# PSUM in attention: paired banks for the row maxima, two banks for the scores

## The chip, the cores and the metric

The kernel runs on one core of a Trainium2 chip. The metric is the time of one execution on the device in microseconds; the median of three runs before the change is 591.74 us (586.51 to 595.52).

## The reference

A cross-attention layer and a routed feed-forward layer, on 4 batches of 512 tokens with 256 features (float32). Cut to what matters here:

```python
kp = ctx @ Wk.T + bk ; qp = layernorm(x) @ Wq.T + bq      # 16 heads of 16 features
att = softmax(einsum('bhqd,bhkd->bhqk', qh, kh) / 4)      # over 512 keys
y = einsum('bhqk,bhkd->bhqd', att, vh)
x = x + (y @ Wc.T + bc)
# then: layernorm, router (top 4 of 32 experts), experts, a shared expert; x = x + out
```

## The kernel before

**Three stages.** A prelude loads and projects the first batch. Attention follows. Then come the shared expert, the 96 tiles of routed tokens, and the sums. The change touches attention alone; the later stages use the same PSUM tiles again under other names.

**Units.** Attention is cut into 256 units. A unit is one head and one tile of 128 queries or keys. 16 units (4 tiles by 4 heads) form a group, 16 groups make the four batches. For each unit TensorE runs two bf16 matmuls of 512 columns. The *maximum matmul* (L679) puts one unit's scores with queries on the partitions into `m_bank`, and VectorE takes the negated maximum over the keys (L1260) into a column of `mx`. The *score matmul* (L667) computes scores with keys on the partitions and subtracts the maximum through three extra rows of the operand; ScalarE takes the exponential of its bank (L881) into a ring of 8 buffers. For every four units TensorE multiplies the exponentials with the values (L693, fp32, called the *value matmuls* below).

**Order.** Every engine walks the same list of slots, each its own program in its own order. In slot s TensorE issues the score matmul of unit s, then the maximum matmul of unit s + 25, then, where s mod 4 is 2, the value matmuls of the quad of units that ends at s - 3, then any *stage* put in that slot (projections of the next batch, transposes, output projection, router; all through the one bank `misc`). So a quad on TensorE is: score, maximum, four times over, then value matmuls. VectorE takes the maximum of unit s + 25, then a part of `split_maxima` if due, then its share of the stages of slot s - 1, statistics, and one step of the routing. TensorE issues in order, so a matmul that waits holds up all behind it.

**Bank rings.** There are 8 banks: three for the scores, three for the maxima, `o_bank` and `misc`. A score matmul waits until the exponential of the unit three before is done (`exp_done`); a maximum matmul waits until the maximum of the unit three before is taken (`m_done`).

**The way of the maxima.** When a group's 16 maxima are there, VectorE splits them into three bf16 parts (L1123 to L1129) around the first two maxima of the next group, and transposes them (L1132). SyncE then writes them with four transfers (L512) into the operand of the score matmuls. The first score matmul of the group (unit 16g) waits for these transfers (`shift`); the transpose sits nine to eight slots ahead of it, behind the maximum of unit 16g + 17.

Of the kernel before, what the change touches and what calls it, by code (L numbers as in the profile page):

```python
# [26 lines left out]
ALU = mybir.AluOpType  # L27
ACT = mybir.ActivationFunctionType
AX = mybir.AxisListType
# [5 lines left out]
P = 128  # L35
B, T, D = 4, 512, 256
# [18 lines left out]
GH = 4  # L55
# [3 lines left out]
ALL = GROUPS * UNITS  # L59
AHEAD = 25  # L60
LAG = 3
S_BANKS, M_BANKS = 3, 3
P_RING = 8

UNROLL = 4
# [107 lines left out]
def norm_gap(which, b):  # L173

    return int(which == 2 or b >= 2)
# [7 lines left out]
def unit(n):  # L183

    g, u = divmod(n, UNITS)
    t, j = divmod(u, GH)
    return g, g // BG, g % BG * GH + j, t, j


def build(nc, x, ctxn, ctxT, wkT, wqT, wcT, bk, bq, bc, rwT, rb, sgT, suT, sdT, wall, out):  # L190
# [4 lines left out]
    with ExitStack() as ctx:  # L195
        def sb(name, shape, dt=F32):
            return ctx.enter_context(nc.sbuf_tensor(name, shape, dt))

        def ps(name, shape, dt=F32):
            return ctx.enter_context(nc.psum_tensor(name, shape, dt))  # L200

        def sem(name):
            return ctx.enter_context(nc.semaphore(name))
# [61 lines left out]
        mx = sb("mx", [P, 2, UNITS])  # L265
# [46 lines left out]
        both = sb("both", [P, 2, 2, TOPK])  # L312
        dest_k = [sb(f"dest_k{i}", [P, 1], I32) for i in range(UNROLL)]

        s_bank = [ps(f"s_bank{i}", [P, T]) for i in range(S_BANKS)]
        m_bank = [ps(f"m_bank{i}", [P, T]) for i in range(M_BANKS)]
        o_bank = [ps("o_bank", [P, T]), m_bank[2]]
        misc = ps("misc", [P, T])

# [19 lines left out]
        m_full = sem("m_full")  # L339
        m_done = sem("m_done")  # L340
# [58 lines left out]
        def slots():  # L399
            return range(FIRST_SLOT, LAST_SLOT + 1)  # L400
# [5 lines left out]
        def split_projection(eng, link, b, name, c):  # L406

            n = projection_no(b, name, c)
            eng.wait_ge(misc_free, through(name, b, c))
            eng.wait_ge(full_rdy, n + 1)  # L410
            if n:
                eng.wait_ge(split, n)
            f, p = full[n % 2], part[n % 2]
            link(eng.tensor_tensor(rest[:, :], f[:, :], p[:, 0, :], ALU.subtract))  # L414
            link(eng.tensor_copy(p[:, 1, :], rest[:, :]))
            eng.tensor_tensor(p[:, 2, :], rest[:, :], p[:, 1, :], ALU.subtract).then_inc(split, 1)
# [685 lines left out]
        def _(dve):  # L1102
# [12 lines left out]
            def split_maxima(g, step):  # L1115

                m = mx[:, g % 2, :].rearrange("p (t j) -> p t j", t=QT)
                r = mres[:, :].rearrange("p (t j) -> p t j", t=QT)
                if step == 0:
                    dve.wait_ge(m_done, UNITS * (g + 1))  # L1120
                    if g:
                        dve.wait_ge(msp, g)
                    link(dve.tensor_copy(msparts[0], m))  # L1123
                elif step == 1:
                    link(dve.tensor_tensor(r, m, msparts[0], ALU.subtract))
                elif step == 2:
                    link(dve.tensor_copy(msparts[1], r))
                else:
                    link(dve.tensor_tensor(msparts[2], r, msparts[1], ALU.subtract))  # L1129
                    if g:  # L1130
                        dve.wait_ge(shift[(g - 1) % 2], 16 * QUARTERS * ((g - 1) // 2 + 1))
                    dve.transpose(mturn[:, :].rearrange("p (q t) -> p t q", t=QT), msplit[:, :, :]).then_inc(msp, 1)  # L1132
# [10 lines left out]
            def norm_statistics(which, b, t):  # L1143

                no = NORM_NO[(which, b)]
                if t == 0:
                    if which == 1:
                        dve.wait_ge(ld_x[b], 16)
                    else:
                        dve.wait_ge(misc_free, through("WC", b, 1))  # L1150
                last = dve.bn_stats(stats[:, t, :], xres[:, b * QT + t, :])
                if t == QT - 1:
                    link(last)
                    if no >= 2:
                        dve.wait_ge(scaled, no - 1)
                    for i in range(QT):
                        last = dve.bn_aggr(mv[:, i, :], stats[:, i, :])  # L1157
                    last.then_inc(var1, 1)
                    if which == 1 and b == 0:
                        norm_scaling(which, b)  # L1160

            def stage(name, *arg):

                if name == "YT":
                    g, = arg
                    dve.wait_ge(misc_full, through(name, *arg))
                    o = misc[:, :].rearrange("p (t j m) -> p t j m", t=QT, j=GH)
                    link(dve.reciprocal(den[:, :, :], o[:, :, :, HD]))
                    gg = g % BG
                    dve.tensor_tensor(y[:, :, gg * GH * HD:(gg + 1) * GH * HD].rearrange("p t (j d) -> p t j d", j=GH),  # L1170
                                      o[:, :, :, 0:HD], den[:, :, :].unsqueeze(3).to_broadcast([P, QT, GH, HD]), ALU.mult)\
                        .then_inc(misc_free, 1)
                elif name == "WC":
                    b, half = arg
                    dve.wait_ge(misc_full, through(name, *arg))
                    dve.wait_ge(resid, b + 1)
                    r = xres[:, b * QT + 2 * half:b * QT + 2 * half + 2, :]
                    dve.tensor_tensor(r, misc[:, :].rearrange("p (t n) -> p t n", t=2), r, ALU.add).then_inc(misc_free, 1)
                elif name == "LG":
                    b = arg[0]  # L1180
                    dve.wait_ge(misc_full, through(name, *arg))
                    dve.tensor_tensor(logits[:, :, :], misc[:, 0:QT * E].rearrange("p (t e) -> p t e", t=QT),
                                      rb_s[:, :].unsqueeze(1).to_broadcast([P, QT, E]), ALU.add).then_inc(misc_free, 1)
                elif name == "RK":
                    b = arg[0]
                    dve.wait_ge(misc_full, through(name, *arg))
                    dve.tensor_tensor(pos[:, :, :], misc[:, 0:QT * E].rearrange("p (t e) -> p t e", t=QT),
                                      region_e[:, :].unsqueeze(1).to_broadcast([P, QT, E]), ALU.add).then_inc(misc_free, 1)

            def route_sub(b):  # L1190

                dve.wait_ge(misc_free, through("LG", b, 0))
                lg, st = logits[:, :, :], rstat[:, :]
                link(dve.tensor_reduce(st, lg, AX.X, ALU.max))
                dve.tensor_tensor(lg, lg, st.unsqueeze(2).to_broadcast([P, QT, E]), ALU.subtract).then_inc(r_sub, 1)
# [57 lines left out]
            for s in slots():  # L1253
                n = s + AHEAD
                if 0 <= n < ALL:
                    g, b, h, t, j = unit(n)
                    if n % UNITS == 0 and g >= 2:
                        dve.wait_ge(msp, g - 1)
                    dve.wait_ge(m_full, n + 1)
                    dve.tensor_reduce(mx[:, g % 2, t * GH + j:t * GH + j + 1], m_bank[n % M_BANKS][:, :], AX.X, ALU.max,  # L1260
                                      negate=True).then_inc(m_done, 1)
                g, u = divmod(n - UNITS, UNITS)
                if 0 <= g < GROUPS and u < 2:
                    split_maxima(g, 2 * u)
                    split_maxima(g, 2 * u + 1)
                for st in STAGES_AT.get(s - 1, ()):
                    stage(*st)
                    if st[0] in ("K", "Q") and st[1] == 0:
                        split_projection(dve, link, 0, st[0], st[2])
                for (which, b), slot in NORM_SLOTS.items():  # L1270
                    for t in range(QT):
                        if s == slot + t // 2 * norm_gap(which, b):
                            norm_statistics(which, b, t)
                for b, slot in ROUTE_SLOT.items():
                    if s == slot + 1:
                        route_sub(b)
                    for step in range(ROUTE_STEPS):
                        if s == slot + 4 + step:
                            route(b, step)
                    for step in range(PLACE_STEPS):  # L1280
                        if s == slot + 15 + step:
                            place(b, step)
# [152 lines left out]
```

## Time and profile before

| | |
|---|---|
| median of three runs | 591.74 us (586.51 to 595.52) |
| the profiled execution: time, span | 591.25 us, 589.5 us |
| TensorE busy | 518.2 us, 88% |
| VectorE busy | 385.9 us, 65% |
| ScalarE busy | 311.5 us, 53% |
| GpSimd busy | 288.2 us, 49% |

The time of an execution is about 1.8 us over its span, the stretch from the first to the last instruction. A busy TensorE is not TensorE at its peak: a matmul's entry holds its way through the array, so two matmuls that follow each other every 0.22 us have entries of 0.38 us.

### The profile page before, as it was taken

What the parts mean: (1) busy time and instruction counts of PE and PEld (TensorE: products, weight loads), DVE (VectorE), ACT (ScalarE), POOL (GpSimd) and SP (SyncE); (2) the same over time, 40 slices, a digit from 0 to 9 for tenths busy, and PEclk for the clock granted to TensorE, in tenths of its full rate; (3) what the DMA queues carried; (4) which work ended last, traced back from release to release, by engine and by line L of the source; (5) the groups of instructions that cost most, each with busy time, mean ns of one, the idle gap of its engine ahead of it and who ended that gap; (6) DMA issues with size and microseconds to landing.
All of it is one profiled execution on the core that took longest, in us unless ns stands there. A gap on an engine that the chain in (4) does not pass through costs nothing. (4 is left out here: it accounts for less than half of the span.)

```text
span 589.5 us, 11274 instructions
## 1 busy us (share of the span) xinstructions
PE 518.2 (88%) x2811; PEld 300.5 (51%) x2812; DVE 385.9 (65%) x1240; ACT 311.5 (53%) x641; POOL 288.2 (49%) x385
## 2 busy tenths in 40 slices
PE   2667899998999889989989898989999999999980
PEld 0222223333434233423423565549999999998650
DVE  2547697768978779789765138236666666665386
ACT  1222566575565555646677122127777777777100
POOL 4626441160813482604261057716777777777352
PEclk9968799998999899989999999989999999999996
DMA  8475262026400168101101994955555556554692
GB/s 235 158 226 168 89 154 55 29 90 171 107 2 29 54 199 244 58 1 58 38 31 56 425 412 160 302 183 148 173 173 173 168 169 182 169 174 140 251 412 78
DMA packets 60233, 90.58 MB, mean 154 GB/s; under 512 B 8390, under 2 KB 50982, under 8 KB 59686
## 3 DMA queue, kind: packets, MB, share of 16 engines
q1 hardware_dynamic: 50214, 66.69, 37.1%
q0 software_dynamic: 7680, 21.37, 10.1%
q10 hardware_dynamic: 2304, 2.10, 1.0%
q8 instruction: 16, 0.26, 0.2%
q14 instruction: 19, 0.16, 0.1%
HBM read 55.56 MB, written 34.28 MB: 152 GB/s over the span
## 5 line engine op out<-in xcount | busy, mean ns | idle before, releaser
L1260 DVE TENSOR_REDUCE mx<-m_bank 128x1 f32<-128x512 f32 x256 | 164.1, 681 | 55.1 <-PE m_bank L679 54.2
L881 ACT ACTIVATE weights<-s_bank 128x512 f32<-128x512 f32 x256 | 141.6, 603 | 89.2 <-PE s_bank L667 88.4
L679 PE MATMUL m_bank<-weights 96*128 96x512 bf16 x256 | 102.3, 406 | 19.3 <-DVE mx L1260 14.1
L1085 POOL DMA_INDIRECT choice_rows<-late,dest_k x96 | 94.4, 983 | 33.9 <-POOL dest_k L1077 23.4
L667 PE MATMUL s_bank<-weights 99*128 99x512 bf16 x256 | 98.8, 393 | 8.8 <-DMA weights<-mturn 7.7
L786 PE MATMUL m_bank<-late,early 128*128 128x128 f32 x768 | 103.0, 278 | 0.1
L786 PEld LDWEIGHTS m_bank<-late,early 128*128 128x128 f32 x768 | 94.8, 194 | 0.4 <-ACT early L912 0.3
L1046 POOL DMA_INDIRECT slot_rows<-xrow,slot_i x64 | 62.5, 977 | 44.6 <-DVEq L1251 25.0
L693 PE MATMUL o_bank<-weights 128*32 128x512 f32 x512 | 70.0, 619 | 0.0
L679 PEld LDWEIGHTS m_bank<-weights 96*128 96x128 bf16 x256 | 29.5, 115 | 67.9 <-DVE mx L1260 45.4
L667 PEld LDWEIGHTS s_bank<-weights 99*128 99x128 bf16 x256 | 26.0, 102 | 68.2 <-ACT weights L881 33.8
L1376 DVE TENSOR_TENSOR late<-m_bank,late 128x128 f32<-128x128 f32 x96 | 28.0, 292 | 49.2 <-ACT late L923 49.1
L912 ACT COPY early<-weights 128x512 f32 x96 | 58.3, 609 | 1.4 <-DVE early L1347 1.4
L414 POOL TENSOR_TENSOR early<-early 128x512 f32<-128x512 f32 x12 | 13.9, 1157 | 74.9 <-ACT early L850 74.9
L899 ACT ACTIVATE early<-s_bank 128x512 f32<-128x512 f32 x16 | 9.6, 597 | 74.0 <-PE m_bank L729 74.0
L1021 POOL TENSOR_SCALAR rstd<-mv 128x4 f32<-128x4 f32 x8 | 1.9, 234 | 94.1 <-DVE mv L1157 94.1
L608 PE MATMUL misc<-early,late 128*128 128x512 f32 x64 | 37.4, 714 | 10.1 <-DMA early<-in_ctxT 6.4
L1365 DVE COPY late<-s_bank 128x256 f32<-128x256 f32 x96 | 40.2, 418 | 0.3 <-PE s_bank L776 0.3
L1347 DVE TENSOR_TENSOR early<-m_bank,early 128x512 f32<-128x512 f32 x16 | 11.0, 690 | 43.6 <-ACT early L899 37.5
L776 PE MATMUL s_bank<-ident,late 128*128 128x128 f32 x192 | 37.0, 275 | 2.4 <-DMA late<-slot_rows 2.3
L776 PEld LDWEIGHTS s_bank<-ident,late 128*128 128x128 f32 x192 | 27.0, 142 | 12.8 <-DVE early L1347 3.1
L933 ACT ACTIVATE late<-s_bank,chosen 128x256 f32<-128x256 f32 x48 | 22.8, 474 | 16.6 <-DVE chosen L1379 11.6
(158 smaller groups left out, 761.0 us busy)
## 6 DMA issues: line engine op xcount, KB each, us to landing
late<-slot_rows SPq DMA_DIRECT2D x96, 134.0 KB
weights<-in_wall SPq DMA_DIRECT2D x4, 3072.0 KB, 20.2
weights<-parts SPq DMA_DIRECT2D x36, 256.0 KB, 4.9
weights<-choice_rows SPq DMA_DIRECT2D x16, 512.0 KB, 11.8
parts<-early SPq DMA_DIRECT2D x16, 384.0 KB, 2.6
slot_rows<-zeros SPq DMA_DIRECT2D x33, 134.0 KB, 3.0
weights<-parts SPq DMA_DIRECT2D x24, 128.0 KB, 2.6
early<-in_ctxT SPq DMA_DIRECT2D x4, 512.0 KB, 5.4
```

The source lines that it names most:

```text
L608: mm = pe.matmul(misc[:, :], w[:, i, c * P:(c + 1) * P], act[:, i, :], start=i == 0, stop=i == C - 1)
L667: pe.matmul(s_bank[s % S_BANKS][:, :], ks[b % 2][0:ROWS, h, t * P:(t + 1) * P], qs[b % 2][0:ROWS, h, :], start=True, stop=True).then_inc(s ...
L679: pe.matmul(m_bank[n % M_BANKS][:, :], qs[b % 2][0:SHIFT_ROW, h, t:T:QT], ks[b % 2][0:SHIFT_ROW, h, :], start=True, stop=True).then_inc(m_ ...
L693: mm = pe.matmul(o_bank[0][32 * j:32 * (j + 1), :], vaug[b % 2][:, t, h + j, :], expo[(first + j) % P_RING], start=t == 0, stop=t == QT - 1)
L776: mm = pe.transpose(s_bank[r % 2][:, i * P:(i + 1) * P], xg[:, r, i * P:(i + 1) * P], ident[:, :])
L786: mm = pe.matmul(m_bank[q][:, a * P:(a + 1) * P], gate_up[q][:, 2 * i + a, :], xT[q][:, i, :], start=i == 0, stop=i == C - 1)
L881: act.activation(expo[s % P_RING], s_bank[s % S_BANKS][:, :], ACT.Exp, scale=SCALE).then_inc(exp_done, 1)
L912: act.copy(gate_up[r % 2], weights[:, bass.ds(w, 2 * C * EH)].rearrange("p (c n) -> p c n", c=2 * C))\
L1046: pool.indirect_dma_start(slot_rows, bass.IndirectOffsetOnAxis(ap=slot_i[:, n:n + 1], axis=0), xrow[:, t, :], None).then_inc(scattered, 16)
L1085: pool.indirect_dma_start(choice_rows, bass.IndirectOffsetOnAxis(ap=dest_k[r][:, 0:1], axis=0), yo[:, r, :], None).then_inc(z_out[r], 16)
L1260: dve.tensor_reduce(mx[:, g % 2, t * GH + j:t * GH + j + 1], m_bank[n % M_BANKS][:, :], AX.X, ALU.max, negate=True).then_inc(m_done, 1)
L1365: dve.tensor_copy(xT[r % 2], s_bank[r % 2][:, 0:D].rearrange("p (c t) -> p c t", c=C)).then_inc(x_rdy, 1)
```

## The change

The four banks of the maxima are now allocated as two pairs; a pair is one tile of 128 x 2 x 512. VectorE skips the maximum of an even unit and takes the maxima of two units, the even and the odd one, by one instruction over a pair, which writes two columns of `mx` and counts `m_done` up by two. A maximum matmul waits, by the same expression with 4 for 3, for `m_done` to reach n - 3: for an even unit that is the pair before last, for the odd unit of a pair nothing more. The scores have two banks instead of three, so a score matmul waits for the exponential of the unit two before. The third name of the list `s_bank`, which later stages use, is now `m_bank[3]`.

```diff
-S_BANKS, M_BANKS = 3, 3
+S_BANKS, M_BANKS = 2, 4
...
-        s_bank = [ps(f"s_bank{i}", [P, T]) for i in range(S_BANKS)]
-        m_bank = [ps(f"m_bank{i}", [P, T]) for i in range(M_BANKS)]
+        m_pair = [ps(f"m_pair{i}", [P, 2, T]) for i in range(M_BANKS // 2)]
+        m_bank = [m_pair[i // 2][:, i % 2, :] for i in range(M_BANKS)]
+        s_bank = [ps(f"s_bank{i}", [P, T]) for i in range(S_BANKS)] + [m_bank[3]]
...
-                    dve.wait_ge(m_full, n + 1)
-                    dve.tensor_reduce(mx[:, g % 2, t * GH + j:t * GH + j + 1], m_bank[n % M_BANKS][:, :], AX.X, ALU.max,
-                                      negate=True).then_inc(m_done, 1)
+                    if n % 2:
+                        dve.wait_ge(m_full, n + 1)
+                        dve.tensor_reduce(mx[:, g % 2, t * GH + j - 1:t * GH + j + 1], m_pair[n // 2 % 2][:, :, :], AX.X,
+                                          ALU.max, negate=True).then_inc(m_done, 2)
```

TensorE's order of work is the same before and after; its banks and the values it waits for differ. Of the quad of slots 19 to 22, before:

```order
L667 MATMUL s_bank1<-weights 128x512 [waits exp_done]
L679 MATMUL m_bank2<-weights 128x512 [waits m_done]
L667 MATMUL s_bank2<-weights 128x512 [waits exp_done]
L679 MATMUL m_bank0<-weights 128x512 [waits m_done]
L667 MATMUL s_bank0<-weights 128x512 [waits exp_done]
L679 MATMUL m_bank1<-weights 128x512 [waits m_done]
L667 MATMUL s_bank1<-weights 128x512 [waits exp_done]
L679 MATMUL m_bank2<-weights 128x512 [waits m_done]
L693 MATMUL o_bank<-weights 32x512 [waits exp_done,o_rdy]
```

And after, the same slots on TensorE:

```order
L668 MATMUL s_bank1<-weights 128x512 [waits exp_done]
L680 MATMUL m_pair0<-weights 128x512 [waits m_done]
L668 MATMUL s_bank0<-weights 128x512 [waits exp_done]
L680 MATMUL m_pair0<-weights 128x512 [waits m_done]
L668 MATMUL s_bank1<-weights 128x512 [waits exp_done]
L680 MATMUL m_pair1<-weights 128x512 [waits m_done]
L668 MATMUL s_bank0<-weights 128x512 [waits exp_done]
L680 MATMUL m_pair1<-weights 128x512 [waits m_done]
L694 MATMUL o_bank<-weights 32x512 [waits exp_done,o_rdy]
```

The third score matmul of a quad now goes into the bank that the first one used, the fourth into that of the second.

VectorE where a group ends and its maxima are split (the first row is the first maximum of the next group), before:

```order
L1260 TENSOR_REDUCE mx<-m_bank0 128x1 [waits m_full,msp]
L1123 CAST msplit<-mx 128x4x4 [waits msp,m_done]
L1125 TENSOR_TENSOR mres<-mx,msplit 128x16 [waits dchain]
L1168 RECIPROCAL den<-misc 128x16 [waits misc_full,dchain]
L1170 TENSOR_TENSOR late<-misc,den 128x4x64 [waits dchain]
L1260 TENSOR_REDUCE mx<-m_bank1 128x1 [waits m_full]
L1127 CAST msplit<-mres 128x4x4
L1129 TENSOR_TENSOR msplit<-mres,msplit 128x4x4 [waits dchain]
L1132 STREAM_TRANSPOSE mturn<-msplit 128x4x32 [waits shift1,dchain]
```

And after, at the same place of VectorE's program (the first row is the last pair of the group that is split):

```order
L1262 TENSOR_REDUCE mx<-m_pair1 128x2 [waits m_full]
L1124 CAST msplit<-mx 128x4x4 [waits msp,m_done]
L1126 TENSOR_TENSOR mres<-mx,msplit 128x16 [waits dchain]
L1169 RECIPROCAL den<-misc 128x16 [waits misc_full,dchain]
L1171 TENSOR_TENSOR late<-misc,den 128x4x64 [waits dchain]
L1262 TENSOR_REDUCE mx<-m_pair0 128x2 [waits m_full]
L1128 CAST msplit<-mres 128x4x4
L1130 TENSOR_TENSOR msplit<-mres,msplit 128x4x4 [waits dchain]
L1133 STREAM_TRANSPOSE mturn<-msplit 128x4x32 [waits shift1,dchain]
```

The two maxima that stood on either side of the first half of the split are now one instruction behind it.

## Rows read from the trace of the kernel before

**Rows 1.** The page: span, and busy time by engine.
```profile
span 589.5 us, 11274 instructions
PE 518.2 (88%) x2811; PEld 300.5 (51%) x2812; DVE 385.9 (65%) x1240; ACT 311.5 (53%) x641; POOL 288.2 (49%) x385
```

**Rows 2.** Table of stretches: length, busy time by engine, granted clock, DMA share, GB/s.
```profile
61.80:322.00 260.20, 239.49 (x1266) 90.36 (x1266) 205.61 (x472) 163.19 (x306) 95.56 (x107) 0.97 0.29 81
135.20:138.50 3.30, 3.30 (x14) 1.26 (x16) 3.19 (x6) 1.96 (x4) 0.00 (x0) 0.50 0.09 22
```

**Rows 3.** Groups by line from 62 to 322 us: busy, mean ns, idle before.
```profile
L1260 DVE TENSOR_REDUCE mx<-m_bank 128x1 f32<-128x512 f32 x231 | 148.5, 681 | 43.6 <-PE m_bank L679 42.6 <-DVE slot_i L1250 0.3
L881 ACT ACTIVATE weights<-s_bank 128x512 f32<-128x512 f32 x256 | 141.6, 603 | 89.2 <-PE s_bank L667 88.4
L667 PE MATMUL s_bank<-weights 99*128 99x512 bf16 x256 | 98.8, 393 | 8.8 <-DMA weights<-mturn 7.7 <-ACT weights L881 1.0
L679 PE MATMUL m_bank<-weights 96*128 96x512 bf16 x231 | 92.3, 400 | 11.4 <-DVE mx L1260 11.1
```

**Rows 4.** Timeline of TensorE over one quad: start, duration, instruction.
```profile
164.06 0.38 PE L667 MATMUL s_bank<-weights 99*128 99x512 bf16 x1
...
164.72 0.38 PE L679 MATMUL m_bank<-weights 96*128 96x512 bf16 x1
164.94 0.38 PE L667 MATMUL s_bank<-weights 99*128 99x512 bf16 x1
...
165.38 0.38 PE L667 MATMUL s_bank<-weights 99*128 99x512 bf16 x1
...
165.90 1.07 PE L693 MATMUL o_bank<-weights 128*32 128x512 f32 x8
166.90 0.39 PE L667 MATMUL s_bank<-weights 99*128 99x512 bf16 x1
```

**Rows 5.** Timeline of ScalarE over the same quad, four exponentials in one row.
```profile
164.48 2.06 ACT L881 ACTIVATE weights<-s_bank 128x512 f32<-128x512 f32 x4 [0.83 <-PE s_bank L667]
```

**Rows 6.** Timeline of VectorE over the same quad and the catching up behind it.
```profile
164.77 0.69 DVE L1260 TENSOR_REDUCE mx<-m_bank 128x1 f32<-128x512 f32 x1 [1.08 <-PE m_bank L679]
165.38 0.17 DVE L1123 CAST msplit<-mx 128x16 bf16<-128x16 f32 x1
...
166.42 0.68 DVE L1260 TENSOR_REDUCE mx<-m_bank 128x1 f32<-128x512 f32 x1
...
167.43 0.47 DVE L1132 STREAM_TRANSPOSE mturn<-msplit 128x128 bf16<-128x128 bf16 x1
167.71 3.61 DVE L1260 TENSOR_REDUCE mx<-m_bank 128x1 f32<-128x512 f32 x6
```

**Rows 7.** Timelines: transpose and the group's first score matmul, groups 1 and 15.
```profile
71.17 0.47 DVE L1132 STREAM_TRANSPOSE mturn<-msplit 128x128 bf16<-128x128 bf16 x1
75.76 0.39 PE L667 MATMUL s_bank<-weights 99*128 99x512 bf16 x1 [0.49 <-DMA weights<-mturn]
304.26 0.47 DVE L1132 STREAM_TRANSPOSE mturn<-msplit 128x128 bf16<-128x128 bf16 x1
308.81 0.82 PE L667 MATMUL s_bank<-weights 99*128 99x512 bf16 x3 [0.42 <-DMA weights<-mturn]
```

**Rows 8.** Timeline of TensorE: first and last score matmul nearer than the new rule allows.
```profile
69.75 0.38 PE L667 MATMUL s_bank<-weights 99*128 99x512 bf16 x1
318.19 0.39 PE L667 MATMUL s_bank<-weights 99*128 99x512 bf16 x1 [0.26 <-ACT weights L881]
```

**Rows 9.** Timeline of TensorE: maximum matmuls that wait: first, longest, last.
```profile
72.14 0.41 PE L679 MATMUL m_bank<-weights 96*128 96x512 bf16 x1
134.77 0.41 PE L679 MATMUL m_bank<-weights 96*128 96x512 bf16 x1 [1.61 <-DVE mx L1260]
298.05 0.41 PE L679 MATMUL m_bank<-weights 96*128 96x512 bf16 x1 [1.02 <-DVE mx L1260]
```

**Rows 10.** Timeline of TensorE at the end of attention.
```profile
320.78 0.22 PE L652 MATMUL misc<-mask,before 128*128 128x128 bf16 x1 [0.88 <-issue]
```

## The prediction

> **What bounds the kernel now.** I read the page first: TensorE is busy 518.2 of 589.5 us, VectorE 385.9 [rows 1]. Busy time alone would say that nothing on VectorE matters. But the change is in attention, so the table of stretches comes next: from 61.8 to 322 us, 260.2 us for 256 units, TensorE is busy 239.5, VectorE 205.6, ScalarE 163.2 [rows 2]. TensorE leads. The groups by line show who makes it wait there: its maximum matmuls were idle 11.1 us for VectorE, its score matmuls 7.7 us for the transfers of the maxima and 1.0 us for ScalarE [rows 3]. So three resources touch the path, and the timelines have to say where.
>
> A quad without a wait or a stage takes 166.90 - 164.06 = 2.84 us on TensorE: eight matmuls, a score matmul every 0.44 us, and about 1.0 us of value matmuls [rows 4]. ScalarE needs (2.06 - 0.60) / 3 = 0.49 us per exponential when they queue, and starts the first 0.42 us behind its matmul [rows 3 to 5]. VectorE is the closer one: six maxima in a row take 3.61 us, 0.60 each [rows 6], plus split, stages and statistics.
>
> The second thing to see is the way of the maxima. In group 1 the transpose starts at 71.17 and the first score matmul of the group at 75.76, 4.59 us later, waiting for the transfer; in group 15 it is 304.26 and 308.81, 4.55 us [rows 7]. I measured this distance in all 15 groups of that kind. In eight it is 4.5 to 4.7 us, in two more (groups 9 and 11) a little over with the same releaser; those ten half-groups end with the transfer, not with TensorE's own work. In the other five TensorE comes later by itself. This splits every group in two halves: the half from the first score matmul to the maximum matmul of unit 16g + 17 counts at full value, and the half behind it, about eight slots, often has slack.
>
> **The change, part by part.**
>
> *One instruction for two maxima.* No row shows a maximum over 1024 elements. From above: 0.69 us for a lone 512 [rows 6] and, for the second 512, the 0.59 us by which queued ones follow each other, (3.61 - 0.68) / 5, so 1.28. From below: a 128 x 16 operation takes 0.17 us and a 128 x 512 one 0.69 [rows 6], a slope of 1.05 ns per element, so 1.22 for 1024. I take 1.23, being the same operation over a longer stream. Two queued singles cost 1.20 to 1.28, so VectorE saves almost nothing when it catches up, and up to 0.14 us a pair when it doesn't. The count of pairs is 128.
>
> The Trainium skill (VectorE: DVE Perf Modes, section on the TRN2 errata) prices a PSUM source at 120 cycles plus one per element at 0.96 GHz: 0.66 us for 512, close to the 0.68 of the row, and 1.19 us for a pair. By that, 128 pairs save 16 us of VectorE, and if all of it were on the path the time would be 575; queued singles at 0.60 us in the row show that the fixed part is mostly overlapped already.
>
> *Four banks, freed in pairs.* A pair can start only when its second matmul is through, 0.44 us later. I checked the steady quad: pair A starts 0.9 us after the quad does, ends at 2.1, and TensorE wants its banks back at 2.84; pair B ends at 3.3 and is wanted at 3.7. So no new wait arises while VectorE is on time, and the odd units never wait. Before, 53 maximum matmuls waited behind a score matmul, the first at 72.14 and the last at 298.05, and together they lost 18.2 us (each start less that of the score matmul ahead, less 0.22) [rows 9]. Most stand four to seven units behind a group's first one, after the split, in the second halves. In halves that end with the transfer they are worth nothing: TensorE would wait for the transfer instead. What remains: in first halves 3.4 us of them, of which I count 2.6. In the second halves without that end (the one with 134.77 [rows 9], and two where a routing step stands between every two maxima) VectorE is simply full, and gets only the pair's saving and the freedom of the odd units: 3.1 us in all.
>
> *The transpose comes earlier.* In the printed group VectorE takes the maximum at 164.77, does half a split and the output's scaling, takes the next one at 166.42, and transposes at 167.43 [rows 6]. With pairs the split and the scaling come first, while the second matmul (164.72 [rows 4]) is under way; the pair starts at about 165.2, ends at 166.4, and the transpose starts 0.33 later, at 166.8: 0.65 us sooner. Six of the ten half-groups that end with the transfer are of this kind; three of them then run into TensorE's own work, so I count 3.3 us, not 3.9.
>
> *Two banks for the scores.* Now the third score matmul of a quad waits for the first exponential and the fourth for the second. With the start at 0, the exponentials end at 0.42 + 0.60 = 1.02 and at 1.51. A matmul that waits starts 0.06 us behind. So the third starts at 1.08 instead of 0.88, and the fourth at 1.57 instead of 1.32 [rows 4, 5]: the quad grows from 2.84 to 3.09 us. Behind the waiting matmul stand the maximum matmul and the value matmuls, so nothing else fills the time. I then looked at each of the 64 quads for the largest such shortfall. 46 have one, the first at 69.75 and the last at 318.19 [rows 8], 16.3 us in sum. 8.2 us of it lie in first halves and count (a few are larger than 0.25 us, where ScalarE does a projection's two copies between two exponentials); 4.0 us in second halves, of which 1.9 us hide behind the transfer and 2.1 us count. The last 4.0 us are in the six quads behind the last maximum; two hide behind the transfer of group 15, and the router's matmul waits 0.88 us at the end anyway [rows 10], which takes up the next, so 1.5 us count.
>
> *What else.* After a long wait TensorE's granted clock is halved for a while: 0.50 from 135.2 to 138.5 [rows 2], behind the wait that ends at 134.77 [rows 9]. At half clock, 3.3 us of work would have taken half; each such stretch costs 1.7 us. The trace has two more such stretches in attention, one of them behind waits for maxima as well, and a slightly shorter wait may avoid one: 1.0 us gain as an even bet. The prelude is led by transfers of the projections; its maxima wait 0.3 us apiece a few times, so 0.5 us. The later stages only get other bank addresses: 0.
>
> **The sum.** Costs 8.2 + 2.1 + 1.5 = 11.8 us. Gains 2.6 + 3.1 + 3.3 + 1.0 + 0.5 = 10.5 us. Net +1.3 us on the profiled execution's 591.25, which lies 0.5 us under the median of 591.74; against the median 593.0.
>
> **The rivals.**
> *The score ring decides (slower).* Its cost is mechanical, a fixed latency in every quad, while the gains need VectorE to be late. If the odd units' freedom is worth nothing because the pair starts later, and all 12.2 us of shortfall up to the last maximum plus 1.5 us count, the time is 591.7 + 13.7 = 605.5. For it: ScalarE holds a bank from 0.42 to 1.02 us in every quad. Against: ten half-groups have slack in the transfer. It decides once less than about 2 us of the gains are real. Chance 0.15.
> *The maxima decide (faster).* If TensorE gets back the 18.2 us of waits, and both clock drops go (3.4 us), against 11.8 us of costs, the time is 591.7 - 9.8 = 582; with the shortfall hidden too, 575. For it: VectorE is busy 205.6 of 260.2 us, and the waits are there. Against: most lie where the transfer ends the half. Chance 0.12 for 585 or less.
> *The change moves nothing.* If the pair costs 1.28 us and stalls shift from one ring to the other, 592 to 597. It can't be told from the forecast. The forecast with it: chance 0.73, own range 586 to 600.
>
> **How the numbers follow.** The predicted time is the likeliest, 593.0. The range adds the near parts of both rivals and the spread of the runs before (586.5 to 595.5): 583 to 603. Two per cent is about what a measurement here can tell from no change: the bounds are 579.9 and 603.6. Faster gets part of the second rival, 0.08; slower most of the first, 0.13; the same, 0.79.
>
> **What would show it.** In the changed profile: the pair's instruction near 1.23 us; quads without a stage at 3.09 us on TensorE, with ScalarE named as the releaser of score matmuls; transpose to first score matmul still at 4.6 us in most groups, but the transpose nearer to its maximum matmul (2.1 us against 167.43 - 164.72 = 2.71); waits of the maximum matmuls for VectorE down by half or more, and none at odd units. The prediction is wrong if VectorE's pair takes over 1.4 us, if the shortfall per quad isn't there (the latency from exponential to matmul being less than it looks), or if the length of attention moves by more than 8 us from 260.2.

## The result, and the profile after

The changed kernel takes 596.98 us in the median of four runs (595.14 to 599.26), against 591.24 us of before in the same comparison: a ratio of 1.0101, interval 1.0064 to 1.0137. Run once more later beside the experiments (below), it was 593.40 us against 591.88, ratio 1.0041, interval 1.0009 to 1.0073. So it is slower by 0.4 to 1.0%, 2 to 6 us. The forecast was 593.0 us, 1.3 us slower; the range holds the time, but the costs and gains that were to make the 1.3 need a look each.

The page of the changed kernel, profiled at 595.88 us:

```profile
span 594.1 us, 11242 instructions
PE 522.7 (88%) x2811; PEld 297.4 (50%) x2812; DVE 377.5 (64%) x1112; ACT 314.2 (53%) x641; POOL 288.0 (48%) x385
```

VectorE has 128 instructions fewer and is busy 8.4 us less than in [rows 1]; TensorE is busy 4.5 us more with the same matmuls (why its entries grew is not shown). The groups by line from 62 to 326 us, columns as in [rows 3]:

```profile
L882 ACT ACTIVATE weights<-s_bank 128x512 f32<-128x512 f32 x256 | 144.3, 600 | 89.3 <-PE s_bank L668 88.8
L1262 DVE TENSOR_REDUCE mx<-m_pair 128x2 f32<-128x1024 f32 x116 | 138.6, 1213 | 51.0 <-PE m_pair L680 49.2 <-DVE slot_i L1251 0.4
L668 PE MATMUL s_bank<-weights 99*128 99x512 bf16 x256 | 99.5, 392 | 14.3 <-DMA weights<-mturn 6.8 <-ACT weights L882 5.6
L680 PE MATMUL m_pair<-weights 96*128 96x512 bf16 x231 | 89.9, 389 | 5.5 <-DVE mx L1262 5.3
```

Beside [rows 3]: the pair takes 1.21 us. TensorE's idle time for VectorE is halved, 11.1 to 5.3 us, and that for ScalarE at the score matmuls grew from 1.0 to 5.6 us. Both are what the change says. The table of stretches (columns as in [rows 2]) over attention, and over a piece of its end:

```profile
62.30:326.20 263.90, 242.76 (x1267) 86.26 (x1267) 196.47 (x358) 166.06 (x306) 95.44 (x105) 0.98 0.29 80
315.20:318.20 3.00, 3.00 (x13) 1.05 (x13) 0.00 (x0) 0.96 (x3) 0.00 (x0) 0.50 0.00 0
```

Attention is 3.7 us longer than in [rows 2], with VectorE busy 9 us less. The timeline of TensorE over one quad and the start of the next shows the ring of two:

```profile
96.94 0.38 PE L668 MATMUL s_bank<-weights 99*128 99x512 bf16 x1
...
97.60 0.38 PE L680 MATMUL m_pair<-weights 96*128 96x512 bf16 x1
98.01 0.39 PE L668 MATMUL s_bank<-weights 99*128 99x512 bf16 x1
...
98.50 0.39 PE L668 MATMUL s_bank<-weights 99*128 99x512 bf16 x1
...
99.04 1.06 PE L694 MATMUL o_bank<-weights 128*32 128x512 f32 x8
100.04 0.39 PE L668 MATMUL s_bank<-weights 99*128 99x512 bf16 x1
```

The third score matmul starts 1.07 us behind the first and the fourth 1.56, and the quad takes 3.10 us, against 0.88, 1.32 and 2.84 in [rows 4]. VectorE at the same place, the split of a group (answering to [rows 6]):

```profile
97.00 0.17 DVE L1124 CAST msplit<-mx 128x16 bf16<-128x16 f32 x1
...
98.08 1.23 DVE L1262 TENSOR_REDUCE mx<-m_pair 128x2 f32<-128x1024 f32 x1
...
99.64 0.47 DVE L1133 STREAM_TRANSPOSE mturn<-msplit 128x128 bf16<-128x128 bf16 x1
```

The transpose starts 99.64 - 97.60 = 2.04 us behind the maximum matmul it waits on, where it was 2.71 before. That is the best case: of the six groups that stood at 2.70 or 2.71 before, three are at 2.04 and the others at 2.35 to 2.59. In the two profiled executions the first halves of the 15 groups grew from 124.0 to 130.0 us in sum, the second halves shrank from 123.0 to 116.5, and the stretch from the first score matmul of the last group to the last value matmul grew from 13.3 to 17.4. These three sums are read from the timelines, with the halves as the prediction cuts them.

### The profile page after: what moved, and what is told of

It reads as the page before. It is cut to its first block and busy times, and to the rows that moved or that the text cites. A ratio compares the mean times of both kernels' runs of the same rounds, so it can differ in the third digit from the quotient of the medians.

```text
span 594.1 us, 11242 instructions
## 1 busy us (share of the span) xinstructions
PE 522.7 (88%) x2811; PEld 297.4 (50%) x2812; DVE 377.5 (64%) x1112; ACT 314.2 (53%) x641; POOL 288.0 (48%) x385
## 5 line engine op out<-in xcount | busy, mean ns | idle before, releaser
L882 ACT ACTIVATE weights<-s_bank 128x512 f32<-128x512 f32 x256 | 144.3, 600 | 89.3 <-PE s_bank L668 88.8
L1262 DVE TENSOR_REDUCE mx<-m_pair 128x2 f32<-128x1024 f32 x128 | 152.8, 1213 | 58.6 <-PE m_pair L680 56.7
L680 PE MATMUL m_pair<-weights 96*128 96x512 bf16 x256 | 99.0, 397 | 12.2 <-DVE mx L1262 8.3
L787 PE MATMUL m_pair<-late,early 128*128 128x128 f32 x768 | 102.6, 277 | 0.6 <-ACT early L913 0.6
L787 PEld LDWEIGHTS m_pair<-late,early 128*128 128x128 f32 x768 | 94.3, 193 | 0.9 <-ACT early L913 0.8
L1378 DVE TENSOR_TENSOR late<-m_pair,late 128x128 f32<-128x128 f32 x96 | 28.0, 292 | 49.0 <-ACT late L924 48.9
L680 PEld LDWEIGHTS m_pair<-weights 96*128 96x128 bf16 x256 | 29.5, 116 | 36.3 <-DVE mx L1262 18.0
L1349 DVE TENSOR_TENSOR early<-m_pair,early 128x512 f32<-128x512 f32 x16 | 11.0, 690 | 45.4 <-ACT early L900 39.3
L777 PEld LDWEIGHTS s_bank<-ident,late 128*128 128x128 f32 x192 | 27.2, 143 | 11.8 <-DVE early L1349 2.2
L934 ACT ACTIVATE late<-m_pair,chosen 128x256 f32<-128x256 f32 x48 | 22.7, 473 | 17.0 <-DVE chosen L1381 11.6
```

The costliest lines, as they stand in the source:

```text
L680: pe.matmul(m_bank[n % M_BANKS][:, :], qs[b % 2][0:SHIFT_ROW, h, t:T:QT], ks[b % 2][0:SHIFT_ROW, h, :], start=True, stop=True).then_inc(m_ ...
L777: mm = pe.transpose(s_bank[r % 2][:, i * P:(i + 1) * P], xg[:, r, i * P:(i + 1) * P], ident[:, :])
L787: mm = pe.matmul(m_bank[q][:, a * P:(a + 1) * P], gate_up[q][:, 2 * i + a, :], xT[q][:, i, :], start=i == 0, stop=i == C - 1)
L882: act.activation(expo[s % P_RING], s_bank[s % S_BANKS][:, :], ACT.Exp, scale=SCALE).then_inc(exp_done, 1)
L1262: dve.tensor_reduce(mx[:, g % 2, t * GH + j - 1:t * GH + j + 1], m_pair[n // 2 % 2][:, :, :], AX.X, ALU.max, negate=True).then_inc(m_done, 2)
```

## Experiments

Ratios are against the kernel before, run on the same chip between them; 1% is 5.9 us, and a difference in us is worked out from the ratio.

**The score ring alone.** The kernel before, with a ring of two for the scores.

```diff
-S_BANKS, M_BANKS = 3, 3
+S_BANKS, M_BANKS = 2, 3
-        s_bank = [ps(f"s_bank{i}", [P, T]) for i in range(S_BANKS)]
+        s_bank = [ps(f"s_bank{i}", [P, T]) for i in range(3)]
```

> The kernel before with the score matmuls confined to two of their three banks; the maxima keep three banks and one instruction each. Theory (the ring of the scores costs 0.25 us in every quad that is not held up otherwise, and the paired maxima give part back): all of the cost and none of the gain, so 8 to 13 us over before, about 600 to 604 us, quads without a stage at 3.09 us. Rival (the paired instruction or the tail's clock cost the time, the ring is hidden behind the transfers of the maxima): within 3 us of before.

Measured: 601.55 us, ratio 1.0162 (1.0113 to 1.0212): 9.6 us over before (the two medians, 601.55 and 590.85, are 10.7 apart). The rival is out: the ring is not hidden, and it is the whole loss and more.

**Where the ring costs.** Three kernels take the kernel before, with its three score banks, and only wait for one exponential more, each in one part of attention.

```diff
-                        pe.wait_ge(exp_done, s - S_BANKS + 1)
+                        pe.wait_ge(exp_done, s - S_BANKS + 1 + int(PART))
+# first halves:  PART = s < 240 and 1 <= s % 16 <= 8
+# second halves: PART = s <= 240 and (s % 16 == 0 or s % 16 > 8)
+# end:           PART = s > 240
```

> The kernel before, three score banks and three maxima banks, but in slots 1 to 8 of each group up to slot 240 the score matmul waits for the exponential two units before. Theory (in the half from a group's first score matmul on, the shortfall of 8.2 us counts in full): 6 to 9 us over before. Rival (a delay anywhere is taken up by later waits): 3 us or less.

> The kernel before, with the same wait only in slots 9 to 16 of each group up to slot 240. Theory (4.0 us of shortfall lie here, of which 1.9 us hide behind the transfer of the maxima): 1 to 3 us over before. Rival (nothing hides): 4 us or more.

> The kernel before, with the same wait only in slots 241 to 255. Theory as predicted (1.5 us count, the rest is taken up by the router's wait): 1 to 2 us over before. Theory after the result (the end of attention is where the change lost 4 us): 3 to 5 us over before, with a stretch at half clock near 315 us.

| part | predicted | measured (ratio, interval) |
|---|---|---|
| first halves | 8.2 us | 7.9 us (1.0134, 1.0097 to 1.0171) |
| second halves | 2.1 us | 0.9 us (1.0016, 0.9998 to 1.0035) |
| end | 1.5 us | 2.1 us (1.0036, 1.0009 to 1.0064) |
| sum | 11.8 us | 11.0 us; all at once (above) 9.6 us |

The same wait costs 7.9 us in one half of the groups and about 1 in the other. At the end, the interval (0.5 to 3.8 us) reaches into both theories; in the profiled execution the last stretch took 15.3 us against 13.3, with no stretch at half clock, which is nearer to the first. That the second halves have room, as the prediction read from the transpose and the transfer [rows 7], holds, but the transfer is only part of the room. The page of the kernel with the wait in the second halves:

```profile
L679 PE MATMUL m_bank<-weights 96*128 96x512 bf16 x256 | 101.7, 404 | 18.0 <-DVE mx L1260 12.2
L667 PE MATMUL s_bank<-weights 99*128 99x512 bf16 x256 | 99.0, 392 | 8.4 <-DMA weights<-mturn 5.9
```

On the pages of three kernels without that wait (before, the wait at the end, and more banks at the end, below) the idle time is 14.1, 14.4 and 15.0 us for VectorE, and 7.7, 9.0 and 5.6 for the transfer. So about 2 us of the delay came off the waits for VectorE; what came off the transfer is inside the spread of these pages. The likely reason is the order on TensorE: a score matmul that comes later also brings the maximum matmuls behind it later, and by then VectorE is further on.

**Four banks, without the paired instruction.** The changed kernel with VectorE taking one bank at a time again.

```diff
-                    if n % 2:
-                        dve.wait_ge(m_full, n + 1)
-                        dve.tensor_reduce(mx[:, g % 2, t * GH + j - 1:t * GH + j + 1], m_pair[n // 2 % 2][:, :, :], AX.X,
-                                          ALU.max, negate=True).then_inc(m_done, 2)
+                    dve.wait_ge(m_full, n + 1)
+                    dve.tensor_reduce(mx[:, g % 2, t * GH + j:t * GH + j + 1], m_bank[n % M_BANKS], AX.X, ALU.max,
+                                      negate=True).then_inc(m_done, 1)
```

> The changed kernel with its four maxima banks and two score banks, but one instruction and one bank for each maximum again. It parts the bank count from the pairing. Theory (the freedom of a fourth bank gives most of what is regained, the pairing itself little, as VectorE saves 0.14 us a pair only where it is not catching up): within 2 us of the changed kernel, 595 to 599 us. Rival (the saving of VectorE's fixed cost is what gives the time back): 4 us or more over the changed kernel, near 602 us.

Measured: 597.84 us, ratio 1.0113 (1.0061 to 1.0164), 6.7 us over before, so about 3 us are won by the fourth bank over the ring alone (the intervals overlap, so this is likely and not shown). Beside the first figure of the changed kernel this is the first theory's case, 0.7 us over it; beside the second it is 4.3 us over, the rival's. What the paired instruction is worth by itself stays open between the two. The groups by line (busy, mean, idle) show the matmuls of the scores and of the maxima, first with three banks (score ring alone), then with four:

```profile
L667 PE MATMUL s_bank<-weights 99*128 99x512 bf16 x256 | 99.6, 392 | 14.5 <-ACT weights L881 6.5 <-DMA weights<-mturn 6.2
L679 PE MATMUL m_bank<-weights 96*128 96x512 bf16 x231 | 90.9, 393 | 9.1 <-DVE mx L1260 8.7
```

```profile
L668 PE MATMUL s_bank<-weights 99*128 99x512 bf16 x256 | 101.1, 397 | 16.4 <-DMA weights<-mturn 9.2 <-ACT weights L882 5.2
L680 PE MATMUL m_pair<-weights 96*128 96x512 bf16 x231 | 91.1, 395 | 2.8 <-DVE mx L1261 2.8
```

Two thirds of the waits for VectorE are gone, 5.9 us, but not their time. In these two profiles 3.0 us of it turn up at the score matmuls, as a longer wait for the transfer of the maxima (6.2 to 9.2 us). Another part turns up at the router's matmul (`RK`), which waits for the mask at the end of VectorE's routing chain: the rows below name no releaser, but the matmul starts 0.10 us behind the instruction that writes the mask. Its rows on TensorE's timeline, of the kernel with three banks for the maxima:

```profile
198.69 0.27 PE L652 MATMUL misc<-mask,before 128*128 128x128 bf16 x1 [2.34 <-issue]
...
270.02 0.22 PE L652 MATMUL misc<-mask,before 128*128 128x128 bf16 x1 [2.33 <-issue]
```

and with four:

```profile
197.93 0.27 PE L653 MATMUL misc<-mask,before 128*128 128x128 bf16 x1 [3.29 <-issue]
...
270.23 0.27 PE L653 MATMUL misc<-mask,before 128*128 128x128 bf16 x1 [3.22 <-issue]
```

The wait grew by 0.9 us in both batches. From the router's logits to the mask, VectorE takes 16.1 and 14.2 us with three banks and 15.8 and 14.2 with four: this stretch is VectorE's, and a bank more mostly moves where TensorE stands still. From before to the changed kernel the waits at this matmul only change places. The second one grew from 0.79 to 2.78 us:

```profile
263.38 0.22 PE L653 MATMUL misc<-mask,before 128*128 128x128 bf16 x1 [2.78 <-issue]
```

But the first fell from 2.34 to 1.38, and the one of 0.88 us at the end [rows 10] is gone: 4.0 us in sum before, 4.2 after.

**The split ahead of the first two maxima, in the kernel before.** The pairing also changed VectorE's order: half of the split and the output's scaling now run ahead of a group's first maxima. This takes that order alone, with three single banks on each side.

```diff
-                if 0 <= n < ALL:
+                late_first = n >= UNITS and n % UNITS < 2
+                for n in () if late_first and n % UNITS == 0 else (n - 1, n) if late_first else (n,):
+                    if not 0 <= n < ALL:
+                        continue
                     ...
+                n = s + AHEAD
```

> The kernel before with VectorE's order of the paired version alone: the first maximum of a group is taken one slot later, together with the second, behind the first half of the split. Theory (the transpose starts 0.65 us sooner in most groups, and this is most of what the paired instruction gave): distance from the maximum matmul to the transpose 2.1 to 2.4 us instead of 2.7, second halves 2 to 3 us shorter, so 587 to 589 us. Rival (three single banks then make the fourth maximum matmul wait): no faster than before.

Measured: 587.02 us, ratio 0.9917 (0.9882 to 0.9952): 4.9 us faster than before, and 6.4 us under the changed kernel (593.40 in the same set). The timelines of VectorE and TensorE at the same group:

```profile
99.67 0.38 PE L679 MATMUL m_bank<-weights 96*128 96x512 bf16 x1
...
100.11 0.38 PE L679 MATMUL m_bank<-weights 96*128 96x512 bf16 x1
```

```profile
99.12 0.17 DVE L1123 CAST msplit<-mx 128x16 bf16<-128x16 f32 x1
...
100.36 1.28 DVE L1263 TENSOR_REDUCE mx<-m_bank 128x1 f32<-128x512 f32 x2
...
101.96 0.47 DVE L1132 STREAM_TRANSPOSE mturn<-msplit 128x128 bf16<-128x128 bf16 x1
```

101.96 - 100.11 = 1.85 us, sooner than with the pair (2.04), since two single maxima can start with the first matmul. The second halves sum to 118.4 us against 123.0 before. The waits for VectorE did not grow (14.1 us on both pages), so the rival is out. The table of stretches over attention, for the profiled execution:

```profile
65.50:322.20 256.70, 233.99 (x1267) 90.50 (x1267) 203.00 (x472) 161.78 (x306) 96.69 (x108) 0.98 0.30 82
```

It is 3.5 us shorter than in [rows 2]. Its granted clock is 0.98 where it was 0.97, so part of this could be a stretch at half clock that did not come; but with the order and more banks at the end (the last kernel below) attention took 257.2 us at 0.97, so the clock alone does not explain the gain.

The order does more here than in the changed kernel. The prediction has ten half-groups that end with the transfer; in nine of them a maximum matmul stands ahead of the transpose (the last group has none left). Summed over these nine, the distance from that matmul to the transpose shrank by 5.4 us here, and by 2.9 and 2.6 us in two profiles of the changed kernel. So the 4.9 us are not what the order is worth there.

**The changed kernel once more.**

> The changed kernel once more, unaltered, so that it and its variants stand against the same runs of before. Both theories: 596 to 598 us. If it is near 594, the difference of 5 us that four banks at the end made was in part between two sets of runs.

593.40 us, 1.0041 (1.0009 to 1.0073), the second figure of the result, and outside what was expected. The two intervals meet between 0.6 and 0.7%; a few us between variants run in different sets are not evidence.

**Two mends of the changed kernel.** In the first, the third and fourth maximum matmul of a quad go ahead of the waiting score matmul; the lines that issued them move into `maximum_matmul`.

```diff
+                early_pair = s >= 0 and s % 4 == 1
+                if early_pair:
+                    maximum_matmul(s + AHEAD)
+                    maximum_matmul(s + AHEAD + 1)
...
-                n = s + AHEAD
-                if 0 <= n < ALL:
...
+                if not early_pair and not (s >= 0 and s % 4 == 2):
+                    maximum_matmul(s + AHEAD)
```

> The changed kernel with the third and fourth maximum matmul of each quad issued ahead of the third score matmul, so that TensorE works while the first exponentials end. Theory (the quad grows only because the waiting score matmul holds up work that is ready): quads fall from 3.09 to about 2.87 us, the sum of quads with such a wait regains 5 to 9 us up to the last maximum, so 588 to 593 us. Rival (the maxima then wait for VectorE instead, or the transfer of the maxima ends most halves): no more than 2 us under the changed kernel.

In the second, scores use four banks once no maxima are left; the wait for the exponential follows the bank.

```diff
+    if s < TAIL:                     # TAIL = 232
+        return s_bank[s % S_BANKS]
+    return [s_bank[0], s_bank[1], m_bank[0], m_bank[1]][s % 4]
```

> The changed kernel, but from slot 232 on, where no maxima are left to take, the score matmuls go round four banks (their two and two of the maxima's). Theory (the end of attention grew by 4.1 us in the profiled runs, by the ring's wait in each of its quads and by a stretch at half clock that those waits brought): 3 to 5 us under the changed kernel, 592 to 594 us, and no half-clock stretch at the end. Rival (the routing chain of VectorE ends attention, as its wait of 0.88 us before showed): no more than 1 us under the changed kernel.

> The changed kernel with both mends: the third and fourth maximum matmul ahead of the third score matmul, and four banks for the scores from slot 232 on. Theory (the two costs of the ring lie at different places and add): 1.5 to 3 us under the changed kernel for the first, 5 us for the second, so 588 to 591 us, at or under the kernel before. Rival (both only uncover the same chain, the transfer of the maxima): as the one with the four banks at the end alone, 591 to 593 us.

Measured: 595.13 us (1.0059, 1.0028 to 1.0090), 591.46 us (1.0014, 0.9982 to 1.0047), and with both 592.82 us (1.0028, 1.0001 to 1.0054). All three lie within the two intervals of the changed kernel taken together, so neither mend is told from no gain by its time; what was expected of the first and of both together (588 to 593 and 588 to 591 us) was missed. The mechanism of the first is there, a quad of 2.88 us (TensorE's timeline, two score matmuls behind the maxima in one row):

```profile
163.47 0.38 PE L685 MATMUL s_bank<-weights 99*128 99x512 bf16 x1
...
164.13 0.81 PE L668 MATMUL m_pair<-weights 96*128 96x512 bf16 x3
164.78 0.64 PE L685 MATMUL s_bank<-weights 99*128 99x512 bf16 x2
165.35 1.07 PE L701 MATMUL o_bank<-weights 128*32 128x512 f32 x8
166.35 0.39 PE L685 MATMUL s_bank<-weights 99*128 99x512 bf16 x1
```

But its maximum matmuls are idle for VectorE 13.4 us on its page, against 8.3 us on the changed kernel's, and the halves sum to about what they did (130.7 and 117.5 us). The expected 5 to 9 us did not come. For the four banks at the end, the profile shows the last stretch back at 13.3 us; the times leave open whether that is 2 or 5 us.

**The end with more banks, and the best version.** The kernel before, with all six banks for the scores from slot 231 on; and this together with the early split.

```diff
+    return s_bank[s % S_BANKS] if s < TAIL else (s_bank + m_bank)[(s - TAIL) % 6]     # TAIL = 231; the waits follow
```

> The kernel before, but from slot 231 on, where the maxima's banks are free, the score matmuls go round all six. Theory (three banks already carry the end, where ScalarE and the routing chain bound it): within 1.5 us of before. Rival (the four banks at the end of the changed kernel gained 5 us where the ring cost only 2, so more banks than three are worth something by themselves): 2 to 3 us under before, 588 us.

> The kernel before with both: the split ahead of a group's first two maxima, and six banks for the scores from slot 231 on. Theory: the two effects add, 586 to 589 us. Rival: as the better of the two alone.

Measured: 591.51 us, 0.9998 (0.9970 to 1.0025), and 585.10 us, 0.9885 (0.9852 to 0.9918). More than three banks at the end are worth nothing that shows by themselves. The version with both is the fastest of the study, 6.8 us under before and just under the range that was expected, but it can't be told from the early split alone.

## Why the prediction came out as it did

The time came out 2 to 6 us over before instead of 1.3. The costs were put at 11.8 us and measured 9.6 to 11.0; the gains were put at 10.5 us and, from the ring alone to the changed kernel, are 3.6 us by the first comparison and 7.2 by the second. Taking the intervals of both kernels together, gains of 10.5 us are outside the first comparison and only just inside the second. The costs came out lower too (though 11.8 us is inside the interval of the ring alone, 6.7 to 12.5), and the two errors in part cancel: that the time lies within 0.4 to 4 us of the forecast is partly luck.

*What bounds attention*: right. TensorE leads, and the groups' halves behave differently; the three kernels with the wait in one part show it at 7.9, 0.9 and 2.1 us.

*The pair's price*: right, 1.21 us for a forecast of 1.23. The figure of the Trainium skill (VectorE: DVE Perf Modes, the section on the TRN2 errata) gives 1.19 us, nearly as close. But the 16 us of savings that come with it are not there: the busy time of the maxima fell from 164.1 to 152.8 us on the pages, and VectorE's in all by 8.4, because queued singles already overlap, as the prediction said.

*Two banks for the scores*: right in mechanism, and nearly in size. The third and fourth score matmul were to start at 1.08 and 1.57 us and start at 1.07 and 1.56; the sum of 11.8 us measured 9.6 to 11.0. In the second halves about 2 us of it come off the waits for VectorE, which the prediction did not have. The end was put at 1.5 us and measured 2.1, with 1.5 inside the interval; the profiles without a stretch at half clock there have 2.0 to 2.5 us. In the profiled run of the changed kernel such a stretch (the second row of the table of stretches above) made it 4.1 us; in the later run of the same kernel there was none, and the last stretch took 15.9 us, 2.5 more than before.

*The transpose comes earlier*: right in mechanism, and the distance of 2.1 us measured 2.04 where it was shown. But not every group gets the 0.65 us: the nine distances ahead of a transfer that ends the half give 2.9 and 2.6 us in sum, in two profiles, for the 3.3 that were booked. The transpose to the first score matmul is at 4.6 us in six of the fifteen groups, not in most, as several of the later groups now end with TensorE's own work. What the distance was worth in time is not measured for the changed kernel.

*Waits of the maxima*: here the prediction failed, in the step that counts 2.6 us of them in the first halves and 3.1 us in the second halves without the transfer's end. The signs in the trace came true (the idle time was halved, and no odd unit waits for VectorE). But counted as the prediction counts its 18.2 us, the waits over 0.1 us (17.8 us in all) were 3.3 us in the first halves before and 1.7 and 2.1 us in two profiles of the changed kernel, so 1.2 to 1.6 us went, not 2.6. In the second halves they fell from 14.5 to 6.4 us, but with two score banks alone they are already at 11.5: the ring's delay and the waits share time, and the sum books each as if the other were not there. Of what is left, part went to the next waits. With four single banks, the idle time for VectorE fell from 8.7 to 2.8 us, and that for the transfer rose by 3.0, that at the router's matmul by 1.8. The prediction named the first of these for ten half-groups, and said that VectorE is simply full in the others; it missed that the router's matmul, a few slots on, waits for the same full engine. How the 3.1 us of the second halves divide is not settled.

*The clock*: the even bet of 1.0 us is open. In two profiles of the changed kernel the stretch at half clock behind 134.77 [rows 9] is not there, but others are, and over attention the granted clock was 0.97 before, and 0.98 and 0.97 after. No run measures the 0.5 us of the prelude.

*The rivals*: the slower one, 605.5 us, needed the gains to be near nothing; the time lies between it and the forecast. The faster one fell: the waits it wanted back were largely removed in one kernel, and it was slower than before. (Its 575 us don't follow from its terms: with the shortfall hidden, 591.7 - 18.2 - 3.4 is 570.)

## What to carry to other kernels

A wait in the profile is worth what the next wait on the same engine doesn't take: before booking one, look at who releases the engine next, and whether that comes from the same resource. And a cost and a gain that fall on the same stretch can't both be booked in full: a delay on TensorE gives VectorE the time that TensorE would have waited for. Moving a bank from one ring to another is paid at a fixed price per turn of the ring (producer, latency, consumer), here 0.25 us in 2.84, wherever nothing hides it; ask which stretches have slack of their own. And where a change mixes several edits, try each alone: here the order that came as a side effect was the only part that made the kernel faster than before.

## What the runs showed of the hardware

One VectorE instruction may read across two PSUM banks at no price that shows: 1024 elements took 1.155 to 1.226 us, while a single 512 took 0.623 to 0.693. From 512 to 1024 that is 1.04 ns per element in the mean (0.681 to 1.213 us), the slope of 1.05 that the prediction has from 16 to 512.

TensorE's granted clock fell to 0.50, the lower of its two levels, from 315.0 us on at the end of attention of the changed kernel, and in the 14 us ahead of it the longest wait is 0.59 us:

```profile
309.64 0.39 PE L668 MATMUL s_bank<-weights 99*128 99x512 bf16 x1 [0.47 <-ACT weights L882]
310.62 0.39 PE L668 MATMUL s_bank<-weights 99*128 99x512 bf16 x1 [0.59 <-ACT weights L882]
...
312.16 1.87 PE L645 MATMUL misc<-rw_s,xn2T 128*128 128x32 f32 x16
...
314.94 0.60 PE L668 MATMUL s_bank<-weights 99*128 99x512 bf16 x1 [0.47 <-ACT weights L882]
315.47 1.93 PE L694 MATMUL o_bank<-weights 128*32 128x512 f32 x8
```

It had run the router's 16 matmuls of 32 columns between these waits for ScalarE; which of the two brought the fall is not shown. Inside the stretch the value matmuls of a quad took 1.93 us instead of 1.07. The same program ran without it another time, so such a stretch is not a fixed part of a kernel's time. Another source of spread is the prelude: the first score matmul started between 60.5 and 65.5 us over the profiled executions, though no kernel changed its transfers.
